# Attention block with layer norm on 8 cores: softmax two batches ahead of the transposes, three probability buffers, last output projections split by contraction chunk

## The diff under test

The transposes, attention and output projection now lag the scores and softmax by two batches (`LAG = 2`) instead of one. `probs`, `v` and the softmax statistics have three buffers (`RING = 3`), the high and low parts of the attention output two, and the rows of x six slots. In loop steps 0 and 1 TensorE has only K, scores, Q and V; the other work of these steps moves behind the loop. The last batches are a loop of three steps and a written-out end. There VectorE normalises all heads (GpSimd normalised half of them before), and the output projections of batches 13 and 14 are cut by contraction chunk and put among the transposes of the next batch. The last two batches use banks of `scores` for attention and projection. The numbers of matmuls, exponentials and normalised elements are the same.

```diff
-    ROW_SLOTS = 2
+    ROW_SLOTS = 6
+    RING = 3
+    LAG = 2
+    LAST = NB - 1
...
-        v = sb("v", [P, 2, D])
-        probs = [sb(f"probs{i}", [P, H, S]) for i in range(2)]
+        v = sb("v", [P, RING, D])
+        probs = [sb(f"probs{i}", [P, H, S]) for i in range(RING)]
...
-            return kq_bank if b in (NB - 3, NB - 1) else oy_bank
+            return oy_bank[:] if b < LAST - 1 else scores[:, b - LAST + 1, :]
...
         @block.gpsimd
...
-            def normalise_late(b):
-                two = b % 2
-                pool.wait_ge(late_inv_ready, b - TAIL + 1)
-                for c in range(KC // 2):
-                    nc.gpsimd.tensor_tensor(probs[two][:, heads(c), :], probs[two][:, heads(c), :],
-                                            inv_sum[:, two, heads(c)].unsqueeze(2).broadcast_to([P, HC, S]),
-                                            ALU.mult).then_inc(late_probs_ready, 1)
...
         @block.scalar
...
+            for t in range(LAST):
...
+                if t < TAIL:
+                    k_out(t + AHEAD)
+                if t >= LAG:
                     for c in range(KC):
-                        probsT_out(t - 1, c)
+                        probsT_out(t - LAG, c)
...
                 exps(t, 0)
-                if t > 0:
-                    oT_high(t - 1)
+                if t >= LAG:
+                    oT_high(t - LAG)
                 for c in range(1, KC):
                     exps(t, c)
...
+                probsT_out(LAST - 2, c)
+            oT_high(LAST - 2)
+            exps(LAST, 0)
+            probsT_out(LAST - 1, 0)
+            probsT_out(LAST - 1, 1)
+            exps(LAST, 1)
+            probsT_out(LAST - 1, 2)
+            probsT_out(LAST - 1, 3)
+            exps(LAST, 2)
+            oT_high(LAST - 1)
+            exps(LAST, 3)
             for c in range(KC):
+                probsT_out(LAST, c)
+            oT_high(LAST)
...
         @block.vector
...
-                upto(dve, pT_done, KC * (b - 2) + c + 1)
+                upto(dve, pT_done, KC * (b - RING) + c + 1)
...
+            for t in range(TAIL, LAST):
+                b = t - LAG - 1
+                residual(b)
+                normalise(t - 1, 3)
+                dve.wait_ge(mask_ready, t + 1)
+                masked_maxima(t, 0)
+                masked_scores(t, 2)
+                masked_scores(t, 3)
+                oT_low(t - LAG)
+                maxima(t, 2)
+                maxima(t, 3)
+                moments_of(b)
+                mean_and_variance(b)
+                normalise(t, 0)
+                normalise(t, 1)
+                v_out(t + 1)
+                result(b)
+                normalise(t, 2)
+            residual(LAST - 3)
+            dve.wait_ge(mask_ready, NB)
+            masked_maxima(LAST, 0)
+            normalise(LAST - 1, 3)
+            masked_scores(LAST, 2)
+            masked_scores(LAST, 3)
+            oT_low(LAST - 2)
+            maxima(LAST, 2)
+            maxima(LAST, 3)
+            moments_of(LAST - 3)
+            mean_and_variance(LAST - 3)
+            normalise(LAST, 0)
+            normalise(LAST, 1)
+            result(LAST - 3)
+            residual(LAST - 2)
+            oT_low(LAST - 1)
+            normalise(LAST, 2)
+            normalise(LAST, 3)
+            moments_of(LAST - 2)
+            mean_and_variance(LAST - 2)
+            oT_low(LAST)
...
         @block.tensor
...
-            k_of(AHEAD)
-            scores_of(0)
-            q_of(AHEAD)
-            v_of(1)
-            for t in range(1, TAIL):
+            for t in range(TAIL):
                 k_of(t + AHEAD)
-                if t == 1:
-                    scores_of(t)
-                probs_transposed(t - 1, 0)
-                probs_transposed(t - 1, 1)
-                if t > 1:
-                    scores_of(t)
-                probs_transposed(t - 1, 2)
-                probs_transposed(t - 1, 3)
+                if t >= LAG:
+                    probs_transposed(t - LAG, 0)
+                    probs_transposed(t - LAG, 1)
+                scores_of(t)
+                if t >= LAG:
+                    probs_transposed(t - LAG, 2)
+                    probs_transposed(t - LAG, 3)
                 q_of(t + AHEAD)
-                attention_out(t - 1)
+                if t >= LAG:
+                    attention_out(t - LAG)
                 v_of(t + 1)
-                output_projection(t - 1)
...
+                if t >= LAG:
+                    output_projection(t - LAG)
+            for t in range(TAIL, LAST):
+                scores_of(t)
+                for c in range(KC):
+                    probs_transposed(t - LAG, c)
+                attention_out(t - LAG)
+                v_of(t + 1)
+                output_projection(t - LAG)
+            scores_of(LAST)
             for c in range(KC):
...
+                probs_transposed(LAST - 2, c)
+            attention_out(LAST - 2)
+            probs_transposed(LAST - 1, 0)
+            probs_transposed(LAST - 1, 1)
+            output_projection(LAST - 2, (0, 1))
+            probs_transposed(LAST - 1, 2)
+            probs_transposed(LAST - 1, 3)
+            output_projection(LAST - 2, (2, 3))
+            attention_out(LAST - 1)
+            probs_transposed(LAST, 0)
+            probs_transposed(LAST, 1)
+            output_projection(LAST - 1, (0, 1))
+            probs_transposed(LAST, 2)
+            probs_transposed(LAST, 3)
+            output_projection(LAST - 1, (2,))
+            attention_out(LAST)
+            output_projection(LAST - 1, (3,))
+            output_projection(LAST)
```

More of the change, by code:

```diff
@@ L75, in gnn_attention @@
         q_all = [sb(f"q_all{i}", [P, KC, GB, S]) for i in range(2)]
-        v = sb("v", [P, 2, D])
-        probs = [sb(f"probs{i}", [P, H, S]) for i in range(2)]
+        v = sb("v", [P, RING, D])
+        probs = [sb(f"probs{i}", [P, H, S]) for i in range(RING)]
         probsT = sb("probsT", [P, H, S])
-        oT_hi = sb("oT_hi", [P, KC * S], F32R)
-        oT_lo = sb("oT_lo", [P, KC * S], F32R)
-        rows = sb("rows", [P, ROW_SLOTS + GB, D])
+        oT_hi = sb("oT_hi", [P, 2, KC * S], F32R)
+        oT_lo = sb("oT_lo", [P, 2, KC * S], F32R)
+        rows = sb("rows", [P, ROW_SLOTS, D])
         adj_in = sb("adj_in", [P, 2, S], I32)
@@ L89, in gnn_attention @@
         bo_all = sb("bo_all", [P, D])
-        neg_max = sb("neg_max", [P, 2, H])
-        exp_sum = sb("exp_sum", [P, 2, H])
-        inv_sum = sb("inv_sum", [P, 2, H])
+        neg_max = sb("neg_max", [P, RING, H])
+        exp_sum = sb("exp_sum", [P, RING, H])
+        inv_sum = sb("inv_sum", [P, RING, H])
         moments = sb("moments", [P, 2, 6])
@@ L110, in gnn_attention @@
         adj_loaded = [sem(f"adj_loaded{i}") for i in range(2)]
-        rows_loaded = [sem(f"rows_loaded{i}") for i in range(ROW_SLOTS + GB)]
-        rows_stored = [sem(f"rows_stored{i}") for i in range(ROW_SLOTS + GB)]
+        rows_loaded = [sem(f"rows_loaded{i}") for i in range(ROW_SLOTS)]
+        rows_stored = [sem(f"rows_stored{i}") for i in range(ROW_SLOTS)]
         cleared, ident_ready = sem("cleared"), sem("ident_ready")
@@ L163, in v_rows @@
         def v_rows(b):
-            return x_raw[:, b - TAIL - 1, :] if TAIL < b <= TAIL + 2 else v[:, b % 2, :]
+            return v[:, b % RING, :]
         def row_slot(b):
-            return b % ROW_SLOTS if b < TAIL else ROW_SLOTS + b - TAIL
+            return b % ROW_SLOTS
         def uses(b):
-            return b // ROW_SLOTS + 1 if b < TAIL else 1
+            return b // ROW_SLOTS + 1
         def row_cells(b):
@@ L198, in is_batch @@
             return 0 <= b < NB
[L200 to L216, removed]
         def splits_x(t):
@@ L272, in _ @@
             load_rows(1)
-            for t in range(TAIL - 1):
+            for t in range(NB + LAG + 1):
                 if splits_x(t) is not None:
@@ L276, in _ @@
                         load_x(splits_x(t), c)
-                load_adj(t + 2)
+                if t + 2 < NB:
+                    load_adj(t + 2)
+                    load_rows(t + 2)
                 if splits_x(t + 1) is not None:
@@ L280, in _ @@
                         load_x(splits_x(t + 1), c)
[L281 to L295, removed]
+                if is_batch(t - LAG - 1):
+                    store(t - LAG - 1)
             for slot in range(ROW_SLOTS):
-                sp.wait_ge(rows_stored[slot], 16 * len(range(slot, TAIL, ROW_SLOTS)))
-            for b in range(TAIL, NB):
-                sp.wait_ge(rows_stored[row_slot(b)], 16)
+                sp.wait_ge(rows_stored[slot], 16 * len(range(slot, NB, ROW_SLOTS)))
         @block.gpsimd
@@ L350, in _ @@
             pool.wait_ge(cleared, 3)
-            for t in range(1, TAIL):
-                b = layernorm_in(t)
+            for t in range(1, NB + LAG + 1):
                 if splits_x(t) is not None:
@@ L355, in _ @@
                         xT_low(splits_x(t), c)
-                if b is not None:
```

(167 more changed lines are left out.)

77 lines of the change are left out of this document (13 added, 64 removed).

## The computation

```python
# x (128, 128, 512), adj (128, 128, 128) int32, W* (512, 512), b* (512,); 16 heads of 32
q, k, v = heads(x @ Wq + bq), heads(x @ Wk + bk), heads(x @ Wv + bv)
scores = einsum('bhqd,bhkd->bhqk', q, k) / sqrt(32)
scores = where(adj[:, None] == 0, -inf, scores)
attn   = softmax(scores, axis=-1)
out    = einsum('bhqk,bhkd->bhqd', attn, v).transpose(0, 2, 1, 3).reshape(b, 128, 512)
y      = out @ Wo + bo
result = (x + y - mean) / sqrt(var + 1e-5)        # over the 512 features
```

## Baseline

| | |
|---|---|
| time, median of 3 (lowest to highest) | 268.92 us (268.82 to 269.17) |
| the profiled execution's own time | 268.99 us |
| its span, slowest core (all cores) | 266.4 us (264.4 to 266.4) |
| TensorE matmul busy | 251.4 us, 94% of the span |
| VectorE busy | 204.2 us, 77% |
| ScalarE busy | 172.1 us, 65% |
| GpSimd busy | 63.1 us, 24% |

### One profiled run, no edit

How to read it: one execution, slowest core, us unless ns; L and a number is a source line. 1 busy time by engine, 2 the same in 40 slices (tenths; PEclk the granted TensorE clock), 3 DMA queues, 4 the chain that set the end, 5 groups by cost and what they waited for, 6 DMA issues and landing times.

```text
span 266.4 us, 5693 instructions; the slowest of 8 cores (264.4 to 266.4 us)
## 1 busy us (share of the span) xinstructions
PE 251.4 (94%) x2066; PEld 202.9 (76%) x2066; DVE 204.2 (77%) x381; ACT 172.1 (65%) x641; POOL 63.1 (24%) x88
## 2 busy tenths in 40 slices
PE   7699999999999999999999999999999996989990
PEld 6588878788788788878788788878888874767770
DVE  2446679975959869595968969595977989999673
ACT  3477318774868467583767667484656869999920
POOL 1000140002065030303056030303013009309322
PEclk9799999999999999999999999999999999999998
DMA  7969910200130202023121203011020531000112
GB/s 144 302 206 208 253 32 14 80 2 0 51 89 31 91 0 91 0 54 117 43 78 53 89 1 91 0 43 50 27 64 2 140 119 42 2 0 4 41 45 113
DMA packets 12124, 18.72 MB, mean 70 GB/s; under 512 B 1600, under 2 KB 3648, under 8 KB 12096
## 3 DMA queue, kind: packets, MB, share of 16 engines
q1 hardware_dynamic: 12096, 18.36, 23.6%
HBM read 14.16 MB, written 4.19 MB: 69 GB/s over the span
## 4 chain that ended last, share of the span: by engine, by line
PE 81%; DVE 8%; ACT 4%; issue 2%; DMA 2%; POOL 0%; SPq 0%; POOLq 0%; DVEq 0%
PE kq_bank L705 31%; PE oy_bank L705 17%; PE pT_bank L705 14%; PE pT_bank L771 9%; PE scores L760 5%; PE oy_bank L784 4%; ACT probs L404 3%; DVE probs L522 3%; DVE neg_max L530 2%; DMA probsT<-xT 2%; ACT probsT L412 1%; DVE moments L571 1%; DVE probs L538 1%; DVE xT_lo L551 0%; PE kq_bank L784 0%
## 5 line engine op out<-in xcount | busy, mean ns | idle before, releaser
L404 ACT ACTIVATE probs<-probs,neg_max 128x128 f32<-128x128 f32 x256 | 99.0, 391 | 8.2 <-DVE neg_max L530 8.2
L522 DVE TENSOR_TENSOR probs<-scores,mask_add 128x512 f32<-128x512 f32 x64 | 40.9, 681 | 27.7 <-PE scores L760 26.8
L404 ACT ACTIVATION_READ_ACCUMULATOR probs<-probs,neg_max 128x1 f32 x256 | 48.5, 190 | 0.0
L412 ACT ACTIVATE probsT<-pT_bank 128x512 f32<-128x512 f32 x64 | 34.6, 593 | 12.0 <-PE pT_bank L771 12.0
L538 DVE TENSOR_TENSOR probs<-probs,inv_sum 128x512 f32<-128x512 f32 x56 | 40.2, 717 | 1.9
L530 DVE TENSOR_REDUCE neg_max<-probs 128x4 f32<-128x512 f32 x64 | 40.6, 675 | 0.0
L771 PE MATMUL pT_bank<-ident,probs 128*128 128x128 f32 x256 | 34.4, 277 | 2.3 <-ACT probsT L412 2.3
L397 ACT ACTIVATE k_all<-kq_bank,bk_col 128x512 f32<-128x512 f32 x14 | 9.6, 687 | 38.4 <-PE kq_bank L705 38.4
L771 PEld LDWEIGHTS pT_bank<-ident,probs 128*128 128x128 f32 x256 | 28.3, 140 | 7.1 <-issue 3.5
L326 POOL TENSOR_TENSOR var_eps<-mean_var,eps 128x1 f32<-128x1 f32 x16 | 3.5, 217 | 123.2 <-DVE mean_var L575 123.2
L705 PE MATMUL kq_bank<-xT_hi,wk_hi 128*128 128x512 f32 x56 | 22.7, 405 | 2.3 <-DVE xT_lo L507 2.2
(11 more groups left out here) (99 smaller groups left out, 466.3 us busy)
## 6 DMA issues: line engine op xcount, KB each, us to landing
rows<-x SPq DMA_DIRECT2D x16, 256.0 KB, 3.0
result<-rows SPq DMA_DIRECT2D x16, 256.0 KB, 2.0
probsT<-xT SPq DMA_DIRECT2D x8, 256.0 KB, 7.2
x_raw<-xT SPq DMA_DIRECT2D x8, 256.0 KB, 3.0
probs<-Wk SPq DMA_DIRECT2D x4, 256.0 KB, 6.8
probs<-Wq SPq DMA_DIRECT2D x4, 256.0 KB, 7.0
probs<-Wv SPq DMA_DIRECT2D x4, 256.0 KB, 4.2
adj_in<-adj SPq DMA_DIRECT2D x16, 64.0 KB, 2.7
```

Source lines behind the costliest of these rows:

```text
L404: last = nc.scalar.activation(probs[two][:, h, :], probs[two][:, h, :], ACT.Exp, bias=neg_max[:, two, h:h + 1], accum_out=exp_sum[:, two, ...
L412: nc.scalar.activation(probsT[:, heads(c), :].rearrange("p h q -> p (h q)"), pT_bank[c % 2][:], ACT.Copy).then_inc(pT_ready, 1)
L522: nc.vector.tensor_tensor(probs[two][:, heads(c), :], scores[:, :, c * S:(c + 1) * S], mask_add[:, two, :].unsqueeze(1).broadcast_to([P, H ...
```

## A guess before measuring

TensorE bounds the loop, VectorE the part behind it: loop end near 206 us plus 55.5 gives 261.5, closing 6.1 makes a span near 267.6, 1.2 us more; shaded towards no change, 269.8 us, range 267.2 to 271.6.

## Measured

New time over old: 1.0275, so slower.

The changed kernel takes 276.72 us (median of 4; 275.97 to 277.43) against 269.05 us for the kernel before on the same chip. The ratio is 1.0275, 95% interval 1.023 to 1.032: slower by 7.4 us between the means, 7.7 between the medians. The direction was forecast, the size was not: 269.8 us was predicted, with a range up to 271.6.

The account below looks back on a forecast made before the run.

Parts of the forecast that it names:

- VectorE sets the pace behind the loop: Behind the loop: VectorE needs about 11.1 us a step plus 0.4 us waiting, TensorE only 9.7 us.
- the loop's steady steps are left alone: Inside the loop: TensorE bounds the ten steps at 152.1 us, its work is unchanged, so they gain nothing.
- two early steps lose 5.9 us of TensorE work after 0.35 us of new waiting: Early loop steps: transposes, attention and output projection leave; the loop ends near 206 us instead of 212.
- the head start: Early loop steps: the 5.9 us of TensorE work they lose, so the loop ends near 206 us instead of 212.
- three steps take 35 us: Behind the loop: three VectorE-paced steps, each about 11.1 us plus 0.4 us for the low part's wait, about 35 us.
- the last batch takes 20.5 us: End of the kernel: the last batch, from its masking to the end of its projection, takes about 20.5 us.
- the normalisations taken from GpSimd eat the head start: Behind the loop: eight normalisations at 0.717 us give VectorE 5.7 us, nearly all of the 5.9 us gained early.
- The strongest way to the other side: Behind the loop: split projections fill gaps, TensorE's idle time falls to about 2.5 us, time 266.7 us; faster given 0.33.

## Looking back

### Why the forecast had the direction right and the size wrong

**The main cause.** The changed kernel is 7.4 us slower (8.0 us by the spans of the profiled executions, in which the parts below are read) because the part behind the loop, whose three steps VectorE paces, takes 59.4 us instead of 48.3. Of these 11.1 us, 5.9 are TensorE work, the transposes, attention and output projection of one batch, which loop step 1 handed over, and the start gives only 4.7 back. Of the other 5.2, 2.8 are more idle time of TensorE (7.6 us instead of 4.8) and 1.6 slow clock; 0.8 wasn't assigned. VectorE has 50.7 us of work there instead of 42.5, since it normalises what GpSimd did and serves one batch more, and in the last stretch a low part stands behind other work on VectorE while TensorE waits 2.71 us for it. A further 1.9 us is lost inside the loop. The experiments show the parts. The kernel before with all normalisations on VectorE is 1.9% slower than before. The changed kernel with that low part moved ahead takes 20.03 us from the residual of batch 12 to that of batch 15 instead of 22.75. With half of the heads of batches 12 to 14 normalised on GpSimd, beside masking and maxima, each step behind the loop is 0.6 us shorter. These last two edits and one reordering on GpSimd inside the loop together bring the kernel from 1.027 to 1.006 of the time before, so 5.5 of 7.2 us come back by placing work differently on VectorE and GpSimd. No run takes the other 1.7 us apart: the lag of two batches itself, the waits of the early steps, and the normalisations of the last batch that stay on VectorE can all be in it.

**That VectorE sets the pace behind the loop: right for the three steps, not for the last batch.** In the second and third step it is busy for 11.4 of 12 us, TensorE for 10.4 to 10.6. With less work for VectorE, where nothing stretched the rest, the steps shrank by as much, and with more (in the kernel before) the part behind the loop grew. In the last batch's stretch it is busy for 16.5 of 22.75 us only: there the order of its work counts, not the amount.

**That the loop's steady steps are left alone: wrong, 1.9 us.** The forecast looked at TensorE's instructions only. In the two loop steps that also split x into its high and low part, GpSimd now computes the inverse deviation behind two low parts of x (2.54 us). VectorE waits 0.70 us for it, then the result takes 1.50 us beside GpSimd, and the low part of the attention output comes too late. With the inverse deviation put first, the wait of 0.70 us is gone and nine steps take 137.0 us instead of 138.6.

**That two early steps lose 5.9 us of TensorE work after 0.35 us of new waiting: right in the work, wrong by 1.7 us in the waiting.** Only one of the two steps lost anything: step 0 held no transposes, attention or projection before. Step 1 fell from 15.73 to 11.75 us, by 4.0 us and not by the 5.9 forecast, because TensorE now waits in it for ScalarE's copy of K (1.14 us) and for VectorE's copy of Q (0.89), which stand in their queues behind exponentials and masking. That the head start still came to 4.7 us on the slowest core is in part luck: in that execution the K projection of step 0 began 0.5 us earlier than in the profile of the kernel before. This term was read from the trace, not isolated by a run.

**That three steps take 35 us: short by 1.7 us.** They take 36.7 (the sum's own three times 11.5 is 34.5, so it was short by 2.2). The sum used durations of VectorE without GpSimd beside it and 0.4 us of waiting a step. Measured are 1.16 us of waiting in the first step and 0.42 in the others, and 0.9 us for a result that takes 0.54 alone.

**That the last batch takes 20.5 us: short by 2.2 us.** From the residual ahead of its masking to the last matmul it takes 22.75 us on the slowest core. The sum had no wait of 2.71 us in it, and none of what followed: the granted clock fell to 0.80 and 0.78 in the two 4 us windows from 250 us on. Cores whose clock held need 21.1 us, so the clock is 1.6 us of this. With that low part moved ahead the same stretch takes 20.03 us, less than the 20.5 of the forecast. The Trainium skill, page "TensorE: Matmul & The Clock Gate", section "Part 1: The HAM clock gate", says that the clock has two states, 1.2 and 2.4 GHz, and that idling puts it back to the lower; the trace agrees in part: the same kernel with the wait cut to 0.66 us kept a granted clock of 1.00 on the same windows, but three of eight cores kept it through the wait of 2.71 us too.

**That the normalisations taken from GpSimd eat the head start: right in direction, too simple as a sum.** 5.7 us of work on VectorE is not 5.7 us of time. Given back to GpSimd at once, it saved nothing, since both engines then worked on SBUF operands together and VectorE was stretched by as much as it was spared (the result 1.25 us instead of 0.90, two normalisations 1.32 and 0.97 instead of 0.69, and a wait of 0.31). Held back until VectorE masks from PSUM, it saved 0.6 us a step.

**The strongest way to the other side,** that split projections would fill TensorE's gaps down to 2.5 us of idle time, didn't come: TensorE was busy for 51.9 of 59.4 us, so idle for 7.6. Whether the split by contraction chunk, or the use of the `scores` banks by the last two batches, gains or loses anything by itself wasn't tried.

### What to carry to other kernels

When a change shifts work of the bounding engine to another stage, sum that stage for every engine: here 5.9 us moved out of a TensorE-bound stage into one that VectorE paces. For each wait on an in-order engine, look at what the instruction stands behind in its queue, on all engines and also in the rare steps that do something more. Work handed to GpSimd paid only beside VectorE instructions that kept their time there: here masking from PSUM and maxima did, and a normalisation (two SBUF inputs) and the result (one) did not.

### What the runs showed of the hardware that was not expected

- GpSimd beside VectorE: normalising 128x512 floats takes VectorE 0.69 us alone and 1.32 us beside GpSimd; subtracting the mean and scaling, with a single 128x512 input, takes 0.54 us alone and 1.49 us beside it. Masking from PSUM (0.64 us each) and maxima (0.63) take the same either way.
- One wait of 2.71 us cost TensorE 1.4 to 1.6 us more through its clock on five of eight cores, and nothing more on the other three. In the kernel before with all normalisations on VectorE, the projection behind a wait of 4.29 us ran 1.6 to 2.4 us longer on every core, and the one behind a wait of 1.96 us ran 1.6 us longer on two of eight.
